# Keys projected for two batches at once in products of 512 columns, with contexts in two pair buffers

### Which function is being tuned?

```python
INNER = 16 * 64
xn = _layernorm(x, ln_gamma, ln_beta, eps)
q = (xn @ w_q).reshape(B, SQ, 16, 64)
kv = context @ w_kv                    # (16, 256, 256) @ (256, 2048)
k, v = jnp.split(kv, 2, axis=-1)
scores = jnp.einsum('bqhd,bkhd->bhqk', q * SCALE, k.reshape(B, SK, 16, 64))
out = jnp.einsum('bhqk,bkhd->bqhd', softmax(scores), v.reshape(B, SK, 16, 64))
...
x = x + xattn0(layernorm(x), ctx)      # layer 1, one shared key/value head
x = x + experts(layernorm(x))          # layer 2, 2 of 8 experts, routed
x = x + xattn1(x, ctx)                 # layer 3, the one above
x = x + grouped_ffn(x)                 # layer 4
```

### What does the change do?

A key tile now covers 128 key channels and the 512 context rows of two batches, 6 products of 512 columns. Tiles are ordered by pairs of batches: 8 key tiles of the pair, then the 4 value tiles of each; the values of batches 12 to 15 still come last. Contexts lie in two buffers of two batches each in place of three of one, 4 KB more in all, and a context is read back into its place behind the last value tile of the batch four earlier. The staging weights start 2 KB lower, VectorE's result buffers are 7 in place of 8, and a key store writes two pieces of 1 KB for each partition, one to each batch.

```diff
-    mem_w = Arena(nc, base1 + WKV_AT - 16 * 1024)
+    mem_w = Arena(nc, base1 + WKV_AT - 18 * 1024)
...
-    TILES = [(b, n) for b in range(16) for n in range(8) if b < 12 or n < 4]
-    TILES += [(b, n) for b in range(12, 16) for n in range(4, 8)]
+    def values_of(b):
+        return [("v", b, n) for n in range(4)]
+
+    TILES = []
+    for b in range(0, 16, 2):
+        TILES += [("k", b, n) for n in range(8)]
+        TILES += values_of(b) + values_of(b + 1) if b < 12 else []
+    for b in range(12, 16):
+        TILES += values_of(b)
     mem_k = Arena(nc, mem_w.at)
-    CHR = [mem_k(f"CHR{i}", [128, 2, 512], f32r) for i in range(3)]
+    CHR = [mem_k(f"CHR{i}", [128, 2, 2, 512], f32r) for i in range(2)]
...
-    KVS = [mem_k(f"KVS{i}", [128, 512], fp32) for i in range(8)]
+    KVS = [mem_k(f"KVS{i}", [128, 512], fp32) for i in range(7)]
...
     def kv_tile(e, w, t):
...
-        if n < 4:
-            for h in range(2):
-                c0 = (2 * n + h) * 128
-                for cc in range(2):
-                    for x, (wi, xi) in enumerate(PAIRS):
-                        i = e.matmul(M[:, h * 256:h * 256 + 256], W1K[wi][:, cc, c0:c0 + 128], c[xi][:, cc, :],
-                                     start=(cc == 0 and x == 0), stop=(cc == 1 and x == 2))
-        else:
-            jt, c0 = (n - 4) // 2, 1024 + n % 2 * 512
-            for cc in range(2):
-                for x, (xi, wi) in enumerate(PAIRS):
-                    i = e.matmul(M[:, :], c[xi][:, cc, jt * 128:jt * 128 + 128], W1K[wi][:, cc, c0:c0 + 512],
+        for cc in range(2):
+            for x, (ci, wi) in enumerate(PAIRS):
+                if kind == "k":
+                    i = e.matmul(M[:, :], W1K[wi][:, cc, n * 128:n * 128 + 128], c[:, :, ci, cc * 256:cc * 256 + 256],
+                                 start=(cc == 0 and x == 0), stop=(cc == 1 and x == 2))
+                else:
+                    r0, c0 = cc * 256 + n // 2 * 128, 1024 + n % 2 * 512
+                    i = e.matmul(M[:, :], c[:, b % 2, ci, r0:r0 + 128], W1K[wi][:, cc, c0:c0 + 512],
                                  start=(cc == 0 and x == 0), stop=(cc == 1 and x == 2))
...
     def context_back(e, w, b):
-        w.wait_ge(s_kvm, TILES.index((b - 2, 0)) if b > 2 else 0)
-        e.dma_start(CHR[b % 3][:, :, :].bitcast(fp32), ctd[b].rearrange("x p c -> p x c")).then_inc(d_kc[b % 3], 16)
+        w.wait_ge(s_kvm, TILES.index(("v", b - 4, 3)) + 1 if b >= 4 else 0)
+        e.dma_start(CHR[b // 2 % 2][:, b % 2, :, :].bitcast(fp32), ctd[b].rearrange("x p c -> p x c")).then_inc(d_kc[b // 2 % 2], 16)
...
     def tile_store(e, w, t):
...
-        e.dma_start((kd if n < 4 else vd)[b][:, n % 4 * 512:n % 4 * 512 + 512], tile_result(t)[:, :]).then_inc(d_ks_rp[t // 2 % 4], 16)
-        if n == (7 if b < 12 else 3) and b + 3 < 16:
-            context_back(e, w, b + 3)
+        if kind == "k":
+            out, src = kd[b:b + 2, :, n * 256:n * 256 + 256].rearrange("b p k -> p b k"), halves(tile_result(t)[:, :])
+        else:
+            out, src = vd[b][:, n * 512:n * 512 + 512], tile_result(t)[:, :]
+        e.dma_start(out, src).then_inc(d_ks_rp[t // 2 % 4], 16)
+        if kind == "v" and n == 3:
+            context_back(e, w, b + 4)
...
-            w.wait_ge(s_kvm, KV_MAIN if i == 1 and p >= 2 else 0)
+            w.wait_ge(s_kvm, KV_MAIN if i == 1 and p >= 1 else 0)
```

More of the change, by code:

```diff
@@ L127, in build, with halves @@
     SB1, TB1, OB1, WB = (0, 1, 2, 3), (4, 5), PS[7], PS[6]
+    def halves(z):
+        return z.rearrange("p (a b) -> p a b", a=2)
     def flat(z):
@@ L365, in tile_result @@
     def tile_result(t):
-        return KVS[t % 8] if t < KV_EARLY else KVM[t % 5]
+        return KVS[t % 7] if t < KV_EARLY else KVM[t % 5]
     def result_free(w, t):
-        p = t - 8 if t < KV_EARLY else t - 5
+        p = t - 7 if t < KV_EARLY else t - 5
         w.wait_ge(d_ks_rp[p // 2 % 4], 32 * (p // 8 + 1) if p >= 0 and not KV_EARLY <= t < KV_EARLY + 5 else 0)
-    d_kc = [sem(f"d_kc{i}") for i in range(3)]
+    d_kc = [sem(f"d_kc{i}") for i in range(2)]
     d_ks_rp = [sem(f"d_ks_rp{i}") for i in range(4)]
@@ L378, in kv_tile @@
     def kv_tile(e, w, t):
-        b, n = TILES[t]
+        kind, b, n = TILES[t]
         M = kv_bank(t)
-        c = [CHR[b % 3][:, j, :].rearrange("p (a b) -> p a b", a=2) for j in range(2)]
-        w.wait_ge(d_kc[b % 3], 16 * (b // 3 + 1))
+        c = CHR[b // 2 % 2]
+        w.wait_ge(d_kc[b // 2 % 2], 32 * (b // 4 + 1))
         if t < KV_EARLY:
@@ L404, in late_tile @@
     def late_tile(e, w, t):
-        b, n = TILES[t]
+        _, b, n = TILES[t]
         M = kv_bank(t)
@@ L408, in late_tile @@
         w.wait_ge(d_ws_wr_wc1, 96)
-        w.wait_ge(d_kc[0], 128 if b >= 14 else 0)
+        w.wait_ge(d_kc[0], 160 if b >= 14 else 0)
         w.wait_ge(s_ge, 4 * NTF)
@@ L412, in late_tile @@
         w.wait_ge(s_kve, max(KV_MAIN, t - 4))
-        jt, c0 = (n - 4) // 2, n % 2 * 512
+        jt, c0 = n // 2, n % 2 * 512
         for cc in range(2):
@@ L429, in late_store @@
     def late_store(e, w, t):
-        b, n = TILES[t]
+        _, b, n = TILES[t]
         w.wait_ge(s_kve, t + 1)
-        e.dma_start(vd[b][:, n % 4 * 512:n % 4 * 512 + 512], KVL[t % 4][:, :]).then_inc(d_ks_rp[t // 2 % 4], 16)
+        e.dma_start(vd[b][:, n * 512:n * 512 + 512], KVL[t % 4][:, :]).then_inc(d_ks_rp[t // 2 % 4], 16)
     def tile_out_dve(e, w, t):
@@ L911, in sp_l0 @@
                     w.wait_ge(d_cd[1], 32 * 7)
-                    for b in range(3):
+                    for b in range(4):
                         context_back(e, w, b)
@@ L1628, in half @@
         return z[:, :, cc * 128:cc * 128 + 128]
-    def halves(z):
-        return z.rearrange("p (a b) -> p a b", a=2)
     mem_t = Arena(nc, base1)
```

### What did one profiled run look like?

How to read it: one execution, slowest core, us unless ns; L and a number is a source line. 1 busy time by engine, 2 the same in 40 slices (tenths; PEclk the granted TensorE clock), 3 DMA queues, 4 the chain that set the end, 5 groups by cost and what they waited for, 6 DMA issues and landing times.

```text
span 1783.2 us, 41324 instructions
## 1 busy us (share of the span) xinstructions
PE 1658.3 (93%) x15930; PEld 1440.7 (81%) x15930; DVE 1316.9 (74%) x2860; ACT 1131.6 (63%) x2880; POOL 792.4 (44%) x1125
## 2 busy tenths in 40 slices
PE   4899999999999999999999969999999999997778
PEld 3567777679888999999999857888888888876666
DVE  4689998642823898888988467887888778768557
ACT  1376777523336787777877467778777877764330
POOL 2234533110011333333332377788788877755310
PEclk8699999999999999999999989999999999999889
DMA  7665565336776767667676732222222222211278
GB/s 192 195 148 117 117 142 120 81 123 226 282 251 215 257 243 256 243 241 266 248 244 230 260 108 66 66 79 87 68 72 91 71 66 67 78 66 49 87 233 298
DMA packets 130581, 283.12 MB, mean 159 GB/s; under 512 B 13809, under 2 KB 73585, under 8 KB 117713
## 3 DMA queue, kind: packets, MB, share of 16 engines
q1 hardware_dynamic: 109984, 168.89, 31.1%
q0 software_dynamic: 20400, 111.59, 18.4%
HBM read 199.03 MB, written 81.13 MB: 157 GB/s over the span
## 4 chain that ended last, share of the span: by engine, by line
PE 65%; POOL 12%; DVE 8%; issue 7%; DMA 5%; ACT 3%; SPq 0%; POOLq 0%; DVEq 0%; ACTq 0%
PE ps L1314 12%; PE ps L1328 11%; PE ps L394 5%; POOL P L230 4%; PE ps L400 4%; PE ps L2173 3%; PE ps L485 3%; PE ps L240 3%; PE ps L2158 3%; PE ps L461 3%; POOL GY L2453 3%; POOL K L2461 2%; PE ps L2196 2%; PE ps L2209 2%; PE ps L561 2%
## 5 line engine op out<-in xcount | busy, mean ns | idle before, releaser
L217 ACT ACTIVATE P<-ps,NM 128x256 f32<-128x256 f32 x512 | 237.9, 494 | 116.6 <-DVE NM L206 116.6
L230 POOL TENSOR_TENSOR P<-P,RS 128x1024 f32<-128x1024 f32 x128 | 244.7, 1918 | 56.1 <-DVE RS L224 55.5
L1314 PE MATMUL ps<-XRP,W1P 128*128 128x256 f32 (+1 forms) x1872 | 225.9, 280 | 3.3 <-DVE W1P L1398 3.3
L1314 PEld LDWEIGHTS ps<-XRP,W1P 128*128 128x128 f32 x1872 | 219.5, 190 | 4.0 <-DVE W1P L1398 3.6
L1328 PE MATMUL ps<-W2P,HP 128*128 128x256 f32 x1704 | 204.1, 278 | 0.0
L1328 PEld LDWEIGHTS ps<-W2P,HP 128*128 128x128 f32 x1704 | 200.2, 188 | 0.0
L613 DVE TENSOR_REDUCE NM<-ps 128x2 f32<-128x512 f32 x256 | 164.4, 685 | 39.6 <-PE ps L461 38.3
L711 ACT ACTIVATE PT<-ps 128x512 f32<-128x512 f32 x256 | 139.2, 597 | 69.7 <-PE ps L473 67.5
L206 DVE TENSOR_REDUCE NM<-ps 128x2 f32<-128x512 f32 x256 | 164.1, 683 | 4.0 <-PE ps L2158 3.0
L1247 POOL DMA_INDIRECT WE<-in_we,WIX x39 | 44.1, 1130 | 266.4 <-DVE W1P L1398 192.5
L240 PE MATMUL ps<-CST,P 128*128 128x128 f32 x1024 | 139.9, 280 | 18.1 <-ACT PT L247 16.7
(11 more groups left out here) (284 smaller groups left out, 3727.1 us busy)
## 6 DMA issues: line engine op xcount, KB each, us to landing
KS<-k_scratch SPq DMA_DIRECT2D x64, 256.0 KB, 3.0
V<-v_scratch SPq DMA_DIRECT2D x16, 1024.0 KB, 6.8
k_scratch<-KVM SPq DMA_DIRECT2D x52, 256.0 KB, 3.4
QS<-q_scratch SPq DMA_DIRECT2D x96, 128.0 KB, 4.5
v_scratch<-KVM SPq DMA_DIRECT2D x40, 256.0 KB, 2.8
ctx_scratch<-CHL SPq DMA_DIRECT2D x32, 256.0 KB, 2.7
CHR<-ctx_scratch SPq DMA_DIRECT2D x16, 512.0 KB, 4.6
ys_scratch<-YS SPq DMA_DIRECT2D x32, 256.0 KB, 7.5
```

What stands on the lines that cost most here:

```text
L217: i = e.activation(self.P[u % 4][:, c, :], PS[SB1[n % 4]][:, y * 256:y * 256 + 256], ACT.Exp, bias=self.NM[:, u % 4, c:c + 1], accum_out=s ...
L230: e.tensor_tensor(p, p, self.RS[:, u % 4, :].unsqueeze(2).to_broadcast([128, 4, 256]), ALU.mult).then_inc(self.s_pn, 1)
L1314: m = e.matmul(PS[p][:, hh * 256:hh * 256 + n], W1P[i % 2][wi][:, cc * 1024 + hc * 128:cc * 1024 + hc * 128 + 128], XRP[i % 2][xi][:, cc * ...
```

### How long did it take before?

| what | us |
|---|---|
| median of three runs (1779.29 to 1781.8) | 1780.65 |
| the profiled execution, its time | 1785.02 |
| the profiled execution, its span | 1783.2 |
| TensorE busy over the span | 1658.3 (93%) |
| VectorE busy | 1316.9 (74%) |
| ScalarE busy | 1131.6 (63%) |
| GpSimd busy | 792.4 (44%) |
| mean granted TensorE clock | 0.966 |
| key products of the first 112 tiles (line 394), first to last start | 341.7 to 565.6 |
| value products of the first 112 tiles (line 400), first to last start | 354.2 to 541.6 |
| DMA busy share, 446 to 500 us | 0.78 |
| DMA busy share, 500 to 566 us | 0.73 |

### What did the forecast say?

TensorE was taken to bound the key and value projection of the second attention, 342 to 566 us. Cheaper key tiles, 2.9 + 1.0 = 3.9 us saved, led to 1776.9 us, range 1772.5 to 1784.

### Faster or slower?

The edit hardly moved the run time (-0.29%).

| | before | after |
|---|---|---|
| median of 20 runs, us | 1782.92 (1778.48 to 1790.76) | 1777.80 (1769.37 to 1785.35) |
| the profiled execution, its span, us | 1783.2 | 1776.3 |
| its products on TensorE | 15930 | 15546 |
| mean granted TensorE clock | 0.966 | 0.967 |

The ratio after to before is 0.9971, with a 95% interval of 0.9957 to 0.9985: by the medians 5.1 us faster, by the interval between 2.7 and 7.7 us. Single runs of one kernel scatter over 12 to 16 us, so the difference of 6.9 us between the two profiled executions is one draw, not the result.

A forecast was written before the change was run, and what follows sets the result against it.

The forecast's parts named there:

- A key tile will cost what a value tile costs: Second attention's key and value projection: with products of 512 columns, a key tile gets 0.05 to 0.075 us cheaper.
- 44 tiles in a row: Key tiles of the second attention that follow each other: 0.065 us saved on each, 2.9 us in all.
- 20 others: The remaining key tiles, such as those between the router's products: 0.05 us saved on each, 1.0 us in all.
- the stop: TensorE idle before the key products of the second attention, 2.9 us in all; noted, but given no gain.
- Nearly all of it arrives at the end: Nearly all of the 3.9 us shortens the kernel, as the expert layer starts on TensorE behind the last key tile.
- The strongest way to the other side: Key stores landing in over 7 us delay ScalarE's copies; TensorE stands 8 us more than it gains, 1785 us; slower: 0.17.
- The wait moved by one weight part: A wait beginning one weight part earlier lies behind another for the same point, so it was given nothing.
- the context loads have lead enough: Context loads for the key and value tiles keep about eight tiles of lead, against 4.6 us to land.

### Why was the prediction right?

The kernel became 5.1 us faster (2.7 to 7.7 us), to a median of 1777.8 us; 3.9 us and 1776.9 us were forecast, inside a range of 1772.5 to 1784 us. That the time came within 1 us is in part luck: the forecast started from 1780.65 us, the median of three runs of the kernel before, and the median of 20 was 1782.92; this start was 2.3 us low and the gain 1.2 us low, and the two errors partly cancel. (1780.65 less 3.9 is also 1776.75, not 1776.9.) The main cause is the shape of the key products. With the changed kernel's key products cut back to 256 columns, and its order by pairs, buffers and store form kept, the time was 1782.6 us and the ratio to the kernel before 1.0002 (0.9983 to 1.0020), against 0.9971 (0.9957 to 0.9985) for the whole change.

- *A key tile will cost what a value tile costs, 0.055 to 0.075 us less.* It does: eight key tiles in a row take 10.88 us after, eight value tiles 10.88 us, and two times four key tiles took 11.5 us before. The streamed columns are the same (3072 for each tile); what goes is 13 ns for each product, since one of 512 columns takes 226.7 ns, 13.4 over 512 / 2.4 GHz, and one of 256 takes 119.8, 13.1 over 256 / 2.4 GHz. Whether those 13 ns belong to the product or to the change of weights before it is open, as each product has a load of its own. They are no constant either: products of 256 columns in the expert layer, with loads of their own, take 113.8 ns in the same trace (48 in 5.46 us), 7 above the streaming. The Trainium skill, page "TensorE: Matmul & The Clock Gate", section "Wait — 56ns, not 53.3ns?", gives 2.5 ns above the streaming for back-to-back products at 2.4 GHz. This trace does not show that figure: with a new load of weights before each product it is 13 ns for the keys and values, five times that.
- *44 tiles in a row at 0.065 us and 20 others at 0.05 us, 3.9 us in all.* The larger term was a little low: in the two kernels without the stop the 44 tiles gave 3.3 us, 0.075 us each, where 2.9 were summed, since the value group taken for the price (5.53 us) was the dear one; most take 5.45. The 20 tiles between other work gave 0.8 us in place of 1.0: from the first key product to the last of the router's logits, 104.7 us became 103.8. Together 4.1 us, inside the interval of the measured 5.1 (2.7 to 7.7), so the 1 us between them asks for no second cause, and the interval rules none of that size out.
- *Nearly all of it arrives at the end, as the experts start on TensorE right behind the last key tile.* In the gap between the medians it does: 5.1 us, and 5.2 us where neither kernel has the stop. In one execution it can't be seen, because the span scatters by more than the gain.
- *The stop of 2.9 us was in the rows and had no term in the sum.* Its price was not all told by the idle time: in that execution TensorE lost another 2.8 us right behind it, at a granted clock of 0.50. It is set off by four gathers of expert weights, of about 1 MB each, issued within 4 us of each other; they make the stores late, the copies wait for their result buffers, and TensorE runs out of banks. Spread over the stretch, in the kernel before and in the changed one, they cause no stop (one profiled execution of each), and the ratio between the two kernels remains 0.9971. So the gain doesn't need the stop that came out cheaper in the profiled execution after (2.1 us, clock at 1.00). With key products of 256 columns in the new order it was 4.4 us and 2.3 us at half clock, so the order, the buffers and the stores don't make it cheap. Whether the stop of the changed kernel is cheaper as a rule is not shown: each kernel has one trace, and the gaps between the medians are known only to some 2.5 to 4 us either way.
- *The strongest way to the other side: key stores in pieces of 1 KB land in over 7 us, TensorE stands for 8 us more than it gains, 1785 us.* They landed in 3.3 us in the median, against 3.4 before. The 1785 us fit 8 us of standing less the 3.9 us gained (1784.8), not 8 us more than the gain, and they lie just above the forecast range. Stores of the same form in the experts' stage take 7.5 us, 7.8 after, so it is not the form that makes those slow.
- *The wait moved by one weight part is free, and the context loads have lead enough.* Both held: TensorE's wait for that weight part before its second group of expert products is 3.3 us in both traces, and no tile waited for a context, though these take 5.2 us to land in place of 4.6.

### What carries over to other kernels?

Where TensorE is the bound and the same weights meet two blocks of input, one product over both saves something for each product dropped: from 256 to 512 columns 13 ns for each of 384 here, 4 to 5 us of 1780. Below 256 columns it is far more: four products of 128 columns take 446 ns here where one of 512 takes 227. Read it from two groups of the trace that stand in a row at full clock, and take several groups, as a single one can be 0.1 us dear. When the gain is smaller than the scatter of runs, compare a stretch between two marks and take stops and half-clock pieces out of it; that gave the same two numbers in five executions, within 0.3 us each.

A stop of TensorE is to be charged with what follows it: look at the granted clock in the window behind the stop before its idle time is taken for its price.

### What did the runs show of the hardware?

- A product of 128 columns with its own load of 128 by 128 weights is hardly cheaper than one of 256: 111.4 ns against 119.8 at full clock, and 226.7 for 512. Cutting the 64 key tiles' products to 128 columns made the kernel 102 us slower than before (ratio 1.055).
- Even products of 8 columns, with loads of 128 by 128 weights of their own, start only every 99 ns at full clock (eight in 0.79 us) and every 189 ns at half clock (eight in 1.51 us); those of 128 columns go from 111.4 to 217 ns. The Trainium skill, page "TensorE: Matmul & The Clock Gate", section "LDWEIGHTS (loading the stationary operand)", puts a load at its columns over 1.2, from which 106.7 ns for 128 columns is an estimate. The rows agree only roughly: 111.4 and 99 ns lie near it at full clock, and at half clock the price doubles, which a load of unchanged duration would not explain.
- In the kernel with products of 128 columns the granted clock was at half for long stretches, although TensorE counted as busy all the time: 0.51 from 416.6 to 449.8 us, behind a stop of 3.0 us, and 0.57 from 486.6 to 504.6 us, with no stop ahead of it and only products of 128 and of 8 columns since 469.8 us. Each time it was back at 1.00 in the value tiles of 512 columns that followed, by 452 and by 511 us. Such products don't always lower it: from 519 to 540 us TensorE ran nothing else and it stayed at 1.00. From 431.9 to 437.1 us, at a clock of 0.50, the DMA share was 0.02, so traffic was not what slowed the products. A full row of busy TensorE is no sign of a full clock.
- Stores of 256 KB to memory in 256 pieces of 1 KB land as fast as in 128 pieces of 2 KB (medians of 3.3 and 3.4 us), with a DMA share of 0.86 from 446 to 500 us (0.78 before).
